# First loads, rest of the text columns and the powers of the last slots reordered in a one-core fused transformer block

## What was changed

On the SP queue the first patches (xa) go out before the bias, the first pair (xb) before the first text columns; the third load of patches goes in front of the wait for the leftover rows, and the reload of leftover rows behind the next pair load. The rest of the text columns (four of five tiles) is loaded in slot -1, not in slot -4, and VectorE takes their statistics in slots 0 and 1 (before: -1 and 0) and normalises all four in slot 2 (before: slots 1 and 2). GpSimd's power for them (`scale_c(1)`) moves to slot 1, behind the power of the next batch. In the last six slots GpSimd computes the power of the next batch before its other work of the slot, and VectorE normalises before it takes the low probabilities.

```diff
@@ SP @@
+            eng.dma_start(xa_sb[:, 0], xa[0]).then_inc(ld_xa[0], 16)
             eng.dma_start(btok_sb[:, :], btok).then_inc(ld_btok, 16)
-            eng.dma_start(xa_sb[:, 0], xa[0]).then_inc(ld_xa[0], 16)
+            eng.dma_start(xb_sb[:, 0], xb[0]).then_inc(ld_xb[0], 16)
             eng.dma_start(hc[:, C_FIRST, :], txtc[:, C_FIRST, :]).then_inc(ld_hc[0], 16)
-            eng.dma_start(xb_sb[:, 0], xb[0]).then_inc(ld_xb[0], 16)
...
+            eng.dma_start(xa_sb[:, 2], xa[2]).then_inc(ld_xa[2], 16)
             eng.wait_ge(left_ready, 1)
...
-            eng.dma_start(xa_sb[:, 2], xa[2]).then_inc(ld_xa[2], 16)
             eng.dma_start(xa_sb[:, 3], xa[3]).then_inc(ld_xa[3], 16)
-            eng.wait_ge(st_left, 16)
-            for odd in range(2):
...
+            def load_left():
+                eng.wait_ge(st_left, 16)
+                for odd in range(2):
...
-            mid_slot = {-4: load_rest_c, 1: lambda: load_weights(0), ...
+            mid_slot = {-1: load_rest_c, 1: lambda: load_weights(0), ...
...
             def slot(i):
                 turn(i + 3)
...
+                if i == -4:
+                    load_pair(0)
+                    load_left()
+                load_single(i)
+                if i > -4:
+                    load_pair({-3: 1, -1: 2}.get(i, (i + 4) // 2 if i > 0 and i % 2 == 0 else NP))
                 if i in mid_slot:
                     mid_slot[i]()
@@ GpSimd, slot @@
-                if i == 0:
-                    scale_c(1)
-                if i in mid_slot:
+                if i < NB - 6 and i in mid_slot:
                     mid_slot[i]()
                 scales(i + 4)
+                if i == 1:
+                    scale_c(1)
+                if i >= NB - 6 and i in mid_slot:
+                    mid_slot[i]()
@@ VectorE @@
-            mid_slot = {-1: lambda: statistics_c(1, 3), 0: lambda: statistics_c(3, NC), 1: lambda: normalise_c(1, 3),
-                        2: lambda: normalise_c(3, NC), 4: lambda: keep_c(1, 3),
+            mid_slot = {0: lambda: statistics_c(1, 3), 1: lambda: statistics_c(3, NC), 2: lambda: normalise_c(1, NC),
+                        4: lambda: keep_c(1, 3),
...
-                low_probs(i)
-                normalise(i + 3)
+                if i < NB - 6:
+                    low_probs(i)
+                    normalise(i + 3)
+                else:
+                    normalise(i + 3)
+                    low_probs(i)
```

More of the change, by code:

```diff
@@ L394, in _ @@
             eng.dma_start(left.rearrange("b n d -> (b n) d"), left_sb[:, :]).then_inc(st_left, 16)
-            eng.dma_start(xa_sb[:, 2], xa[2]).then_inc(ld_xa[2], 16)
             eng.dma_start(xa_sb[:, 3], xa[3]).then_inc(ld_xa[3], 16)
-            eng.wait_ge(st_left, 16)
-            for odd in range(2):
-                p = slice(HB * (1 - odd), HB * (1 - odd) + NL)
-                eng.dma_start(h[p, 2 * (2 + odd) + 1:2 * NB:4, :],
-                              left[2 + odd:NB:2].rearrange("n r d -> r n d")).then_inc(ld_left, 16)
+            def load_left():
+                eng.wait_ge(st_left, 16)
+                for odd in range(2):
+                    p = slice(HB * (1 - odd), HB * (1 - odd) + NL)
+                    eng.dma_start(h[p, 2 * (2 + odd) + 1:2 * NB:4, :],
+                                  left[2 + odd:NB:2].rearrange("n r d -> r n d")).then_inc(ld_left, 16)
             def turn(n):
@@ L436, in load_class_biases @@
                     eng.dma_start(dst, src).then_inc(ld_ain[0], 16)
-            mid_slot = {-4: load_rest_c, 1: lambda: load_weights(0), 3: lambda: load_weights(1), 23: load_class_biases,
+            mid_slot = {-1: load_rest_c, 1: lambda: load_weights(0), 3: lambda: load_weights(1), 23: load_class_biases,
                         24: lambda: load_ain1(0, 1), 25: lambda: load_ain1(1, 2), 26: lambda: load_ain1(2, 4),
@@ L455, in turn2, with load_single @@
                                         v2[:, b, 0:n, :].rearrange("p k w -> p (k w)")).then_inc(xt2_there[b], 16)
-            def slot(i):
-                turn(i + 3)
+            def load_single(i):
                 if valid(i + 8, NB):
@@ L462, in slot, with load_pair @@
                     eng.dma_start(xa_sb[:, i % 4], xa[i + 8]).then_inc(ld_xa[i % 4], 16)
-                p = {-4: 0, -3: 1, -1: 2}.get(i, (i + 4) // 2 if i > 0 and i % 2 == 0 else NP)
+            def load_pair(p):
                 if valid(p + 2, NP):
@@ L467, in slot @@
                     eng.dma_start(xb_sb[:, p % 2], xb[p + 2]).then_inc(ld_xb[p % 2], 16)
+            def slot(i):
+                turn(i + 3)
+                if i == -4:
[4 more added lines that the diff above has]
+                    load_pair({-3: 1, -1: 2}.get(i, (i + 4) // 2 if i > 0 and i % 2 == 0 else NP))
                 if i in mid_slot:
```

## The program it belongs to

```python
h = patches @ W.T + b                      # 32 x 196 x 192
h = concatenate([h, txt], axis=1)          # 32 x 273 x 192
x = layernorm(h)
h = h + softmax(causal(x @ x.T / sqrt(192))) @ x
y = layernorm(h)
cls, patch = y[:, :6], y[:, 6:]
h = h + concatenate([routed_experts(cls), gelu(patch @ fc1.T + b1) @ fc2.T + b2], axis=1)
```

## Baseline

| what | before |
|---|---|
| median of 3 runs | 430.35 us (428.15 to 431.83) |
| profiled execution, its own time | 432.43 us |
| profiled execution, span | 430.6 us |
| TensorE busy | 416.5 us (97%) |
| VectorE busy | 295.4 us (69%) |
| ScalarE busy | 249.7 us (58%) |
| GpSimd busy | 172.7 us (40%) |
| TensorE waits up to 50 us: for the first patches | 2.6 us |
| the same: for the turned tiles of the first batch | 0.8 us |
| the same: for the probabilities at 45.7 us | 1.5 us |

### Its profile

How to read it: one execution, slowest core, us unless ns; L and a number is a source line. 1 busy time by engine, 2 the same in 40 slices (tenths; PEclk the granted TensorE clock), 3 DMA queues, 4 the chain that set the end, 5 groups by cost and what they waited for, 6 DMA issues and landing times.

```text
span 430.6 us, 9577 instructions
## 1 busy us (share of the span) xinstructions
PE 416.5 (97%) x3526; PEld 346.8 (81%) x3526; DVE 295.4 (69%) x864; ACT 249.7 (58%) x498; POOL 172.7 (40%) x258
## 2 busy tenths in 40 slices
PE   6999899999999999899999999999999999999996
PEld 5989899999999999656669587697777766667786
DVE  0577698988898887746886356576488777666553
ACT  1143545555566645589863747737466787666662
POOL 2356533365666556710346043142235433444100
PEclk9999999999999999999998899999999999999999
DMA  7998998776899675766686040330421233332111
GB/s 223 241 251 211 208 226 193 166 185 175 193 192 210 167 180 125 134 185 133 157 115 166 2 128 2 75 75 0 75 61 41 48 75 75 88 75 65 44 32 59
DMA packets 80145, 54.40 MB, mean 126 GB/s; under 512 B 64355, under 2 KB 70348, under 8 KB 80003
## 3 DMA queue, kind: packets, MB, share of 16 engines
q1 hardware_dynamic: 80099, 53.80, 53.7%
HBM read 30.66 MB, written 7.94 MB: 90 GB/s over the span
## 4 chain that ended last, share of the span: by engine, by line
PE 74%; DVE 7%; POOL 6%; ACT 4%; DMA 4%; issue 3%; SPq 1%; DVEq 0%; ACTq 0%; POOLq 0%
PE bank L546 11%; PE bank L770 8%; PE bank L772 8%; PE bank L771 8%; PE bank L746 5%; PE bank L747 5%; PE bank L748 5%; PE bank L749 5%; PE bank L750 5%; PE bank L828 2%; DMA xt<-v 2%; DVE x L1250 2%; PE bank L604 2%; PE bank L811 2%; PE bank L809 2%
## 5 line engine op out<-in xcount | busy, mean ns | idle before, releaser
L1404 DVE SCALAR_TENSOR_TENSOR glo<-g,up,ghi 128x512 f16<-128x512 f32 (+2 forms) x108 | 82.2, 767 | 67.5 <-ACT ghi L960 67.4
L951 ACT ACTIVATE g<-bank,b_sb,down 128x512 f32<-128x512 f32 (+2 forms) x108 | 81.0, 753 | 45.7 <-PE bank L750 45.6
L770 PE MATMUL bank<-w2hi,ghi 128*128 128x192 f16 (+2 forms) x414 | 101.9, 246 | 0.0
L771 PE MATMUL bank<-w2lo,ghi 128*128 128x192 f16 (+2 forms) x414 | 101.8, 246 | 0.0
L772 PE MATMUL bank<-w2hi,glo 128*128 128x192 f16 (+2 forms) x414 | 101.8, 246 | 0.0
L960 ACT ACTIVATE ghi<-g,up 128x512 f16<-128x512 f32 (+2 forms) x108 | 75.0, 699 | 0.0
L546 PE MATMUL bank<-wtok_sb,xa_sb 128*128 128x192 f32 x384 | 69.2, 330 | 2.6 <-DMA xa_sb<-in_xa 2.6
L546 PEld LDWEIGHTS bank<-wtok_sb,xa_sb 128*128 128x128 f32 x384 | 61.8, 190 | 2.9 <-DMA xa_sb<-in_xa 2.9
L1098 POOL TENSOR_TENSOR v<-x,v 128x512 f16<-128x512 f32 (+2 forms) x18 | 20.6, 1142 | 93.5 <-ACT v L923 93.4
L1083 POOL TENSOR_TENSOR v<-x,v 128x384 f16<-128x384 f32 x32 | 28.4, 889 | 65.4 <-ACT v L896 65.4
L896 ACT CAST v<-x 128x384 f16<-128x384 f32 x32 | 16.4, 512 | 58.3 <-DVE x L1250 58.3
(11 more groups left out here) (188 smaller groups left out, 857.1 us busy)
## 6 DMA issues: line engine op xcount, KB each, us to landing
xa_sb<-in_xa SPq DMA_DIRECT2D x32, 384.0 KB, 3.6
xb_sb<-in_xb SPq DMA_DIRECT2D x16, 384.0 KB, 5.0
out_ab<-h SPq DMA_DIRECT2D x15, 384.0 KB
aout_sb<-in_aout SPq DMA_DIRECT2D x5, 576.0 KB, 4.7
h<-in_txtb SPq DMA_DIRECT2D x16, 90.0 KB, 4.1
xt<-v SPq DMA_TRANSPOSE x82, 3.4
ain_sb<-in_ain SPq DMA_DIRECT2D x2, 576.0 KB, 5.4
ain_sb<-in_ain SPq DMA_DIRECT2D x3, 288.0 KB, 3.1
```

The lines of the kernel that those rows point to most:

```text
L770: eng.matmul(out, hi, w2hi[:, q, :], start=(q == 0), stop=False)
L771: eng.matmul(out, hi, w2lo[:, q, :], start=False, stop=False)
L951: eng.activation(g32[:, u % 4, 0:N], ps_f1[u % 4][:, 0:N], ACT.Gelu, bias=b1_sb[:, q:q + 1], scale=down[:, 0:1]).then_inc(gelu_done, 1)
L1404: eng.scalar_tensor_tensor(glo[:, s % 2, q, 0:N], g32[:, u % 4, 0:N], up[:, 3:4], ghi[:, s % 2, q, 0:N], ALU.mult, ALU.subtract).then_inc( ...
```

## Measured

Run time went up by 2.0%.

| | before | after |
|---|---|---|
| median | 428.63 us (428.15 to 431.83, 6 runs) | 438.83 us (437.39 to 440.08, 6 runs) |
| profiled execution, own time and span | 432.43 us, 430.6 us | 438.47 us, 436.7 us |
| TensorE busy | 416.5 us (97%) | 418.3 us (96%) |
| ratio after to before | | 1.0201, 95% interval 1.0161 to 1.0241 |

A forecast was written before the change was run, and what follows sets the result against it. TensorE, busy for 97% of the span, was taken to bound the kernel, so only its waits count. The sum was 430.35 + 2.3 - 2.2, about 430.5 us, no change beyond 1%; range 426.8 to 433.2 us.

The forecast's parts named there:

- I put this stage at 2.3 us lost: Rest of the text columns: late load stalls VectorE, then TensorE; 2.3 us lost net, with the 0.4 us of first loads counted.
- The gap of TensorE: Before the weighted sum that began at 33.9 us: TensorE waits about 3 us for VectorE's work on the late text columns.
- things that paid little: Set against the gap: GpSimd's power moved out of the next batch's way, and a 1.5 us TensorE wait at 45.7.
- The way to slower that was named: Text takes 6 us to land, early loss 3.5 us, late gain falls to GELUs: about 434.8 us; slower had chance 0.07.
- Both should go: 2.2 us gained: Last slots: TensorE's waits of 1.02 and 1.17 us for turned tiles vanish, 2.2 us gained and carried to the end.
- First loads: Kernel start: first patches go out one place earlier, first pair before the text; some 0.4 us of TensorE's initial wait saved.

## Review

### Why the prediction was wrong

The prediction was 430.5 us, no change, as the sum of 2.3 us lost at the text columns (the 17 last rows of each batch) and 2.2 us gained in the last slots. Measured were 438.83 us against 428.63. A time given as a point (at 31.3 us) counts from the start of the profile's span.

- **Main cause.** The rest of the text columns was loaded three slots later, behind a pair load of patches and in front of a turning DMA, while VectorE's in-order list reached its first statistics of them at 31.3 us. VectorE stood for 5.76 us, and TensorE behind it for 6.22 us. With this load alone put back to its old slot the changed kernel took 429.63 us, a ratio of 0.9974 to the kernel before (0.9939 to 1.0009); with the text-column part alone on the kernel before, VectorE waited 6.24 us, TensorE 6.23 us, and the time was 436.11 us against 431.49.
- **The mechanism of that loss was forecast, its size was not: the failed step is "I put this stage at 2.3 us lost".** The load was put at 4.8 us to landing, the median of the patch loads in that stretch of before, and took 6.24. It was priced without what it does to the load beside it and that load to it: the pair load issued 0.5 us ahead of it took 6.7 us to land, and 6.7 to 6.8 us in all three profiles with the late text load, against 4.6 us in the kernel before and 4.3 with only the text load put back (that the two slow each other is read from these times, not tested by itself). So VectorE started at 37.05, not at 35. The gap of TensorE was put at about 3 us, where the terms of the prediction itself give 3.5 (35 and 0.9, 0.9 and 0.6 us of VectorE's work, against 33.9), and was 6.22; TensorE also came to that point 0.7 us earlier than before, so more of VectorE's delay was left to wait for.
- **The gap was then talked down by things that paid little.** TensorE's wait of 1.55 us at 45.74 in the kernel before was to take in part of the delay; it took in 0.76, as a wait of 0.79 us still stood in front of the same weighted sum, now at 51.93. GpSimd's power for these columns, moved out of the way of the next batch's, was worth nothing while VectorE stood: the next batch's power was done at 32.35, and the normalisation that uses it began at 39.14.
- **The clock was left out.** TensorE idled from 33.1 to 39.35 and then ran at 0.50 of its clock, 1.2 GHz. The 13 matmuls of one weighted sum took 2.05 us (39.35 to 41.40) and had taken 1.09 (33.87 to 34.96). The Trainium skill, "TensorE: Matmul & The Clock Gate", HAM oscillation, describes a wait for data after which the array starts cold; the trace agrees, with 0.50 behind the wait.
- **The sum as measured.** The weighted sum of slot 1 began 5.48 us later (39.35 against 33.87) and that of slot 2 6.95 us later (45.90 against 38.95), so about 1.5 us went to the low clock, as TensorE was busy throughout from 39.35 on. The shorter wait gave 0.76 back, and the weighted sum of slot 3 began 6.19 us later (51.93 against 45.74): 6.2 us, not 2.3.
- **The way to slower that was named came true in its condition.** It had the text take 6 us to land, as it did (6.24), and priced that at 3.5 us lost early and 434.8 us in all with the late gain gone. Its own terms add to 433.9 (430.35 and 3.5), and its early loss, built on the same gap and without the clock, was too small by 2.7 us.
- **Last slots: "Both should go: 2.2 us gained" failed too.** Meant were TensorE's waits of 1.02 and 1.17 us for turned tiles in the last slots. With the new order of the last six slots alone on the kernel before (430.1 us against 431.49, no difference clear of the scatter), the stretch from slot 3's weighted sum to the last batch's scores took 137.93 us against 138.17: 0.2 us. GpSimd's work, taken out of the chain, ran beside VectorE instead: a pair of normalisations that took 0.67 us took 1.79 beside GpSimd instructions of 1.16 and 0.68 us, and 1.28 beside one of 1.00. With only GpSimd's half of that order, the low probabilities took 1.05 and 1.18 us instead of 0.63. The Trainium skill, "SBUF — State Buffer", Who interferes with whom, has VectorE, in its modes that use two ports, and GpSimd share one port pair that whoever issues first holds for its whole instruction; the trace agrees, as the first normalisation of the stretched pair starts at 176.58, behind the start of the GpSimd instruction that runs from 176.45 to 177.61, takes 1.15 us instead of 0.37 and ends at 177.73, 0.12 us after it. With GpSimd's work moved behind the powers and away from the normalisations, the stretch became only 1.0 us shorter; that work then ran beside later low probabilities, which took 1.18 and 1.15 us where they had taken 1.03 and 0.62. What bounds the rest was not settled.
- **First loads.** The 0.4 us forecast for sending the first patches out earlier could not be told apart from the scatter: slot 3's weighted sum began at 44.42 us with the new loads and the text load early, and at 44.6 to 45.7 in four kernels with the old loads.
- **What stays open.** The profiles differ by 6.1 us, the medians by 10.2. Two things scatter. The weighted sum of slot 3 began at 51.93 and 53.13 in two profiles of the changed kernel, and at 44.42 to 45.74 in the five profiles with the text load early, so the early loss is 6.2 to 8.7 us by the pair that is taken. And the feed-forward part holds a stretch at TensorE's lower clock (0.67 over 230 to 240 us in the profile of before) that costs about 3.3 us: the part behind the last scores takes 246.7 us with it and 243.4 in two profiles that show 1.00 there; three profiles show about half of it. The kernel before had it in some executions only: it ran between 427.8 and 433.5 us, with a mean clock of 0.999 or 1.000 in 10 of 32 executions and 0.988 to 0.996 in the others. The early stretch alone would leave a mean of about 0.992 (an estimate from the rows of 30 to 48 us: granted clock 0.97, 0.50 and 0.96 over three stretches of 6 us, so 3.4 us of clock lost in 436.7), and all ten executions of the changed kernel had 0.984 or 0.988. So the later stretch, in part or whole, was there in all ten. That the early stall brings it on is not shown: one of four executions with the text-column part alone had 0.992, and no run takes the early stall and the later stretch apart.

### What to carry to other kernels

Before a load is moved later, find the first reader in its engine's list, take that reader's time from the trace, and price the landing with the loads that are issued beside it, not by the median of the others (here 6.24 us, not 4.8); an engine that runs in order turns a late side load into a stall of everything behind it. A gap of the bounding engine should be carried in full to the next point where that engine is again continuously fed, and a wait further on should not be credited in full when the same chain ends it (here 0.76 of 1.55 us were taken in). Work moved off a chain has to run somewhere: look at what stands beside it on VectorE and GpSimd at its new time.

### What was not expected of the hardware

A text load of 357 KB took 6.24, 6.24 and 6.37 us from issue to landing in three profiles, and the pair load of 384 KB issued about 0.5 us before it 6.7 to 6.8 us; without the text load behind it the pair load took 4.6 us (before) and 4.3 us (text load early again). TensorE fell to 0.50 of its clock near 235 us in the profile of before, and near 243 us in that of the changed kernel, with no wait recorded around it (busy for 10.00 of 10 us); what brings that on is not known from these runs.
